# Two weights stored chunk by chunk in device memory for a cross-attention and FFN kernel

**Profiler page.** One profiled execution on the slowest core, in us unless ns is written; L12 is line 12 of the kernel. 1 busy time (PEld: TensorE's weight loads), 2 busy tenths in 40 slices (PEclk: granted clock), 3 DMA queues, 4 the chain that ended last, 5 costly groups with the idle time before them and its releaser, 6 DMA issues.

```text
span 165.7 us, 2059 instructions; the slowest of 8 cores (163.4 to 165.7 us)
## 1 busy us (share of the span) xinstructions
PE 148.6 (90%) x736; PEld 98.2 (59%) x736; DVE 109.7 (66%) x214; ACT 79.1 (48%) x121; POOL 79.7 (48%) x52
## 2 busy tenths in 40 slices
PE   0669886993999999999999999999999989999991
PEld 0537665682888888878864434345433326888890
DVE  0517996143254567777797856758699896699862
ACT  3121478862655322122258968448478962211341
POOL 1002679998660000004993997969849640000081
PEclk9995999999999999999999999999999999999999
DMA  4979998999909996535025000000000002000015
GB/s 129 141 168 365 316 338 210 198 297 163 211 27 232 227 262 210 211 67 191 0 32 229 0 0 0 4 4 0 0 4 2 2 4 67 8 2 0 0 63 190
DMA packets 8976, 18.95 MB, mean 114 GB/s; under 512 B 1394, under 2 KB 2306, under 8 KB 8322
## 3 DMA queue, kind: packets, MB, share of 16 engines
q1 hardware_dynamic: 8642, 17.73, 40.4%
q0 software_dynamic: 320, 1.05, 2.1%
HBM read 11.24 MB, written 1.05 MB: 74 GB/s over the span
## 4 chain that ended last, share of the span: by engine, by line
PE 63%; DMA 15%; POOL 5%; SPq 5%; issue 5%; DVE 3%; ACT 2%; POOLq 0%
PE ps L559 13%; PE ps L410 10%; DMA ctx_sb<-in_ctx,rows_i 10%; PE ps L393 7%; PE ps L395 7%; PE ps L394 7%; PE ps L439 7%; PE ps L429 5%; DMA w_raw<-in_w 5%; PE ps L447 4%; DVE m_run L973 3%; POOL sums L858 3%; SPq L318 3%; POOL ctx_sb L834 2%; SPq L317 2%
## 5 line engine op out<-in xcount | busy, mean ns | idle before, releaser
L973 DVE TENSOR_REDUCE m_run<-ps 128x1 f32<-128x512 f32 x64 | 44.0, 692 | 16.9 <-PE ps L410 16.3
L698 ACT ACTIVATE prob<-ps 128x1024 f32<-128x1024 f32 x32 | 31.3, 1023 | 12.4 <-PE ps L429 12.0
L858 POOL TENSOR_TENSOR sums<-prob 128x2048 f32<-128x2048 f32 x7 | 32.1, 4589 | 10.4 <-ACT prob L698 10.4
L410 PE MATMUL ps<-ks,qs 97*128 97x512 f32 x64 | 26.7, 420 | 0.4 <-DVE m_run L973 0.4
L429 PE MATMUL ps<-qs,ks 99*128 99x512 f32 x64 | 20.3, 411 | 0.0
L410 PEld LDWEIGHTS ps<-ks,qs 97*128 97x128 f32 x64 | 11.9, 187 | 13.7 <-DVE m_run L973 10.1
L841 POOL TENSOR_TENSOR wf_lo<-wf_raw,wf_hi 128x512 fp32r<-128x512 f32 x4 | 5.1, 1291 | 28.4 <-ACT wf_hi L670 28.4
L439 PE MATMUL ps<-prob,vals 128*32 128x512 f32 x128 | 17.0, 604 | 0.0
L899 POOL TENSOR_TENSOR y_out<-y_out,x 128x512 f32<-128x512 f32 x3 | 3.9, 1295 | 23.9 <-ACT y_out L817 23.9
L429 PEld LDWEIGHTS ps<-qs,ks 99*128 99x128 f32 x64 | 11.3, 189 | 6.6 <-ACT prob L698 3.2
L471 PE MATMUL ps<-w_hi 128*128 128x512 f32 x16 | 6.1, 520 | 7.5 <-ACT w_hi L670 7.5
(11 more groups left out here) (135 smaller groups left out, 325.6 us busy)
## 6 DMA issues: line engine op xcount, KB each, us to landing
w_raw<-in_w SPq DMA_DIRECT2D x8, 256.0 KB, 8.0
x_sb<-in_x SPq DMA_DIRECT2D x1, 1024.0 KB, 11.2
wq_raw<-in_wq SPq DMA_DIRECT2D x1, 1024.0 KB, 10.3
wk_raw<-in_wk SPq DMA_DIRECT2D x1, 1024.0 KB
wv_raw<-in_wv SPq DMA_DIRECT2D x1, 1024.0 KB
w_raw<-in_w SPq DMA_DIRECT2D x1, 1024.0 KB, 27.5
qs<-qst_hi SPq DMA_DIRECT2D x4, 256.0 KB, 8.0
ks<-kst_hi SPq DMA_DIRECT2D x4, 256.0 KB, 3.8
```

The costliest lines, as they stand in the source:

```text
L410: M.matmul(ps[:, 4 + turn % 2, :], qs[0:MASK_ROW + 1, h, qt * P:(qt + 1) * P], ks[0:MASK_ROW + 1, h, :], start=True, stop=True).then_inc(n ...
L698: A.activation(prob[:, u % 4, 2 * half:2 * half + 2, :], ps[:, 2 * half:2 * half + 2, :], ACT.Exp, scale=SCALE).then_inc(exp_done, 1)
L858: G.tensor_tensor(sums[:, pair % 2, :, :], prob[:, u % 4, :, :], prob[:, u % 4 + 1, :, :], ALU.add).then_inc(sum_done, 1)
L973: V.tensor_reduce(dst, ps[:, 4 + turn % 2, :], AX, ALU.max).then_inc(nat_done, 1)
```

**Starting point.**

| what | us |
|---|---|
| time, median of 3 runs | 167.29 (166.87 to 169.04) |
| the profiled execution's own time | 167.57 |
| its span, slowest core (8 cores: 163.4 to 165.7) | 165.7 |
| busy in the span: TensorE | 148.6 (90%) |
| busy in the span: VectorE | 109.7 (66%) |
| busy in the span: ScalarE | 79.1 (48%) |
| busy in the span: GpSimd | 79.7 (48%) |
| chain that ended last, share of TensorE | 63% |
| chain that ended last, share of DMA | 15% |
| median time to landing of a 256 KB chunk of w1 or w2 | 8.0 |

**Computes.**

```python
def _layernorm(x, axis=-1, eps=1e-05):
    m = jnp.mean(x, axis=axis, keepdims=True)
    v = jnp.var(x, axis=axis, keepdims=True)
    return (x - m) / jnp.sqrt(v + eps)

# cross-attention: Q = layernorm(x), K = V = ctx; 16 heads of 32
q = _split_heads(Q @ W_q.T + b_q)
k = _split_heads(K @ W_k.T + b_k)
v = _split_heads(V @ W_v.T + b_v)
scores = jnp.einsum('bhqd,bhkd->bhqk', q, k) * scale
scores = jnp.where(mask == 0, -jnp.inf, scores)
attn = jax.nn.softmax(scores, axis=-1)
out = jnp.einsum('bhqk,bhkd->bhqd', attn, v)
...
x = x + out @ W_o.T + b_o

# FFN on layernorm(x): three products in a row, no function between them
h = jnp.einsum('btc,cd->btd', h, weight)        # w1
h = jnp.einsum('btc,cd->btd', h, aux_weight1)   # w2
h = jnp.einsum('btc,cd->btd', h, aux_weight2)   # w3
x = x + jnp.tanh(h + bias)
```

**Patch.** The host stores w1 and w2 as [chunk, partition, column] instead of [partition, chunk, column]. A chunk's transfer then reads 256 KB in one contiguous stretch; before, it read 128 pieces of 2 KB that begin 8 KB apart. What is written in SBUF, the order of the transfers and the semaphores are the same.

```diff
@@ -314,8 +314,8 @@
             for kc in range(KC):
                 if kc == 2:
                     sp.dma_start(x_sb[:, :, :], x.rearrange("(t p) d -> p t d", p=P)).then_inc(x_in, 16)
-                sp.dma_start(w1_raw[:, kc, :], w1[:, kc, :]).then_inc(w12_in[kc], 16)
-                sp.dma_start(w2_raw[:, kc, :], w2[:, kc, :]).then_inc(w12_in[kc], 16)
+                sp.dma_start(w1_raw[:, kc, :], w1[kc]).then_inc(w12_in[kc], 16)
+                sp.dma_start(w2_raw[:, kc, :], w2[kc]).then_inc(w12_in[kc], 16)
                 if kc == 0:
                     sp.dma_start(mask_sb[:, :], mask).then_inc(mask_in, 16)
                     sp.dma_start(const[:, :], const_in).then_inc(const_ld, 16)
@@ -1208,7 +1208,7 @@
     bias = [by_row(get["L0_xattn_b_q"]).reshape(KC, P).T, by_row(get["L0_xattn_b_k"]).reshape(KC, P).T, get["L0_xattn_b_v"].reshape(KC, P).T]
     shared = {
         "wq": chunks(by_row(get["L0_xattn_W_q"].T)), "wk": chunks(by_row(get["L0_xattn_W_k"].T)), "wv": chunks(get["L0_xattn_W_v"].T),
-        "wo": chunks(get["L0_xattn_W_o"].T), "w1": chunks(get["L0_ffn_weight"].T), "w2": chunks(get["L0_ffn_aux_weight1"]),
+        "wo": chunks(get["L0_xattn_W_o"].T), "w1": get["L0_ffn_weight"].T.reshape(KC, P, D), "w2": get["L0_ffn_aux_weight1"].reshape(KC, P, D),
         "w3": chunks(get["L0_ffn_aux_weight2"]), "bqkv": _np.ascontiguousarray(_np.concatenate(bias, 1)),
         "bo": get["L0_xattn_b_o"], "fb": get["L0_ffn_bias"], "ident": _np.eye(P, dtype=_np.float32), "constants": constants(),
     }
```

**Effect.** The edit saved 1.5% of the run time.

| | before | after |
|---|---|---|
| time, median of 20 runs each | 167.23 us | 164.83 us |
| ratio of after to before (95% interval) | | 0.985 (0.982 to 0.988) |
| the profiled execution's own time | 167.57 us | 163.77 us |
| its span, slowest core | 165.7 us | 161.9 us |
| ScalarE begins to split the last chunk of w1 and w2 (mean of 8 cores) | 17.90 us | 15.56 us |

The kernel is faster by 1.5%, which is 2.5 us of 167.2 (2.0 to 3.0 by the interval). Some executions of either kernel run in a slower state of the chip; the medians here are of all 20, the ratios in this document of the others alone. The two profiled executions lie 3.8 us apart, more than the medians, so the times inside them are good for where the gain arises and a little too large for how much it is. After L559 nothing more is won: the mean lead is 3.7 us there and 3.6 us at the end.

What follows compares the result with a forecast made beforehand. The prediction took the first 20 us as waiting for loads, with little of their gain reaching the end through the ctx gathers. Gain 0 to 2 us, likeliest 1: 167.3 - 1.0 = 166.3 us, range 164.3 to 168.0.

Steps and rivals of the forecast that it cites:

- Step 1: First 20 us, chunk loads of w1 and w2: if half the gap to 365 GB/s closed, last chunk lands 2 to 3 us earlier.
- Step 2: Issue of the ctx gathers at 20.90 us: at most 0.9 us earlier, about 1 us more if TensorE's passes quicken.
- Step 3: After the last ctx gather is issued: its 16.13 us of transfer stay, in a queue with the other loads.
- Step 4: From 44 us to the end: the work only shifts.
- The feared crowding of adjacent reads: Adjacent reads of eight cores crowd memory; chunks and gathers 3 us later, about 170 us; slower by over 2% given 0.05.

**Why the prediction was right in its direction and too small in its size.**

**The main cause.** The reads of w1 and w2 were slow because the 2 KB pieces of a chunk began 8 KB apart. With adjacent pieces the last chunk is taken up at 15.6 us instead of 17.9 (mean of eight cores), TensorE begins the projection of v 3.7 us earlier in the profiled execution, and the time falls by 1.5% (2.5 us). What stands behind those reads in the queues comes earlier with them: GpSimd issues the first gather of ctx 2.0 us earlier, and TensorE transposes the last gathered tile 3.8 us earlier. The spacing and not the adjacency does it: with one spare chunk in memory, so that pieces begin 10 KB apart, the kernel took 0.979 (0.968 to 0.990) of the time before; with 16 KB between them 1.009 (1.004 to 1.014), slower than before; with 4 KB 0.986 (0.978 to 0.994). Number and size of the packets were the same in all of them. That pieces a power of two apart meet in the same part of the memory, the more so the larger the power, is a reading that fits these numbers; the meeting itself isn't seen in a trace.

**Step 1, part of the slowness is the scattered reads: right.** The prediction supposed that half of the gap to 365 GB/s might close and the last chunk land 2 to 3 us earlier. Core 0 moved 274 GB/s from 8 to 11 us where it had moved 87 (mean of the eight cores 278 where it had been 184), and the last chunk was taken up 2.15 us earlier on it, 2.34 us in the mean. The reason it gave was blurred, though: "side by side instead of 8 KB apart" names two things, and only the second counts.

**Step 2, the gathers of ctx can be issued at most about 2 us earlier: right.** Core 0 issued the first at 19.25 us instead of 20.90, the mean of the cores at 18.90 instead of 20.93. On core 0 they now wait for the list of rows and not for the low parts of w2.

**Step 3, behind the last gather its 16.13 us of transfer stay: wrong, and this is the term that was mis-sized.** The prediction moved the gathers' issue and left their length as it was, though it saw that they travel beside other loads. On core 0 they took 9.8 us to land instead of 13.6 (medians), the longest 10.0 instead of 16.1, and TensorE's waits of 2.6 us for them vanished; in the mean of the eight cores the medians are 11.0 instead of 12.8 us, the longest 12.4 instead of 14.6, the waits 0.1 instead of 1.4. The 16.13 us were no property of the gathers: they shared the DMA engines with the 1 MB loads of wq, wk, wv and w3, all of which were late. Before, the issue of one chunk load held the SyncE queue of core 0 for 3.75 us, so that wq was issued at 11.59 us; after, it is issued at 7.41 us (means of the cores 9.30 and 7.73 us). The load of w3, the last of the four, landed at 39.8 us before and at 35.4 us after (means of eight cores, issue plus time to landing). The first gather is issued 2.0 us earlier in the mean and the last tile is transposed 3.8 us earlier; the 1.8 us between the two are the part that the sum left out. From 25 to 41 us TensorE was busy for 13.1 us before and 15.0 us after (means). With the changed storage but the first gather issued 1.4 us later than before the change, the projection of v still began 1.3 us earlier and the kernel took 0.988 (0.983 to 0.993) of the time before. In that run a delay of 3.4 us cost 2.35 us; by this price some 1.4 of the 3.7 us come through the earlier issue and 2.3 through the emptier queues. Both are rough estimates, as the delay also held up GpSimd's low parts of wq on half of the cores.

**Step 4, from 44 us on the work only shifts: right.** In the profiled executions the mean lead of the cores is 3.7 us at the projection of v and 3.6 us at the end.

**The sum.** The forecast was a gain of 0 to 2 us, likeliest 1; measured are 2.5 (2.0 to 3.0) and 164.8 us, inside the range of 164.3 to 168.0 but near its lower end. The range held because it went 1 us lower than the sum's own 165.3 us, for which no reason was given; to that extent it was luck. The feared crowding of adjacent reads did not come; it is the reads 8 and 16 KB apart that are slow.

**What the slowest core hides.** In the kernel before, the even cores moved 87, 76, 120 and 120 GB/s from 8 to 11 us and their odd neighbours 287, 304, 280 and 195. Each two together had 315 to 400 GB/s; after the change they have 511 to 598. With w1 alone stored by chunks three cores were as quick in the profiled execution as after the whole change (160.8, 160.9 and 161.2 us), the slowest about as slow as before (164.8 us), and the ratio was 1.000 (0.995 to 1.005). Over the timed runs its fastest core gained 1.2 us (162.6 to 161.4), but the mean core only 0.3 and the slowest 0.1: for the measured time a remedy that helps some cores is worth nothing until it helps the last one, and why half of the change helps the mean core so little stays open. The Trainium skill, page "HBM Reference", section "Specifications (TRN2)", says that the two cores of a memory domain share its bandwidth. That one of two neighbours goes short while the other doesn't is in line with a shared memory, but a limit on what the two can have together isn't what held them back: before the change the two moved at most 400 GB/s together in this stretch, after it up to 598. Which of them goes short isn't fixed (with w1 alone it was core 1 of the first two and core 7 of the last two, where before it had been cores 0 and 6).

The Trainium skill, page "DMA: Bandwidth & Descriptors", section "Latency and other measured facts", tells of copies that slow down where the rows lie a large power of two apart (512 KiB and more, with 16 KiB tiles) and that recover with 4 KiB of padding. These runs show a like pattern much further down: at 8 KB with 2 KB pieces, mended for the most part by 2 KB of padding (last chunk at 16.4 us, for 17.9 without it and 15.6 with adjacent pieces). That the channels of the memory are what collides is an inference on the page, and stays one here.

**What stays open.** Whether the conflict is between successive pieces of one DMA engine or between engines. With 2 KB of offset after every eight partitions nothing was won (1.008, 1.003 to 1.014), but the source then had one dimension more, and its first issue took 0.72 us instead of 0.39. Nor is it known why pieces 16 KB apart cost what they do: from 2 to 18 us the cores moved 264 GB/s in the mean, more than with 8 KB (251; with 2, 4 and 10 KB 280, 269 and 273), and yet the last chunk was taken up later (19.5 us for 17.9). Each spacing was profiled once, and the padded tensors are also larger than the others.

**What to carry to other kernels.**

When the DMA engines are busy and the rate is low, look at the spacing of the pieces in memory beside their size: with 2 KB pieces that begin 8 KB apart two neighbouring cores together moved 367 GB/s, with the layout by chunks 555 and with a spare 2 KB per row 515 (means of four pairs, 8 to 11 us). Count such a gain not only by the transfer that is quicker, but also by all that stand behind it in the same queues. And read such a change by the slowest core: with half of the remedy here (w1 alone) three of the eight cores were quick in the profiled execution and the time was as before.

**What the runs showed of the hardware that was not expected.**

- How soon 2 KB pieces land depends on their spacing, and not by its size alone: the last chunk was taken up at 15.6 us with 2 KB, 16.8 with 4 KB, 17.9 with 8 KB, 16.4 with 10 KB and 19.5 with 16 KB.
- With 16 KB the cores part into two groups, with the last chunk at 16.4 to 18.2 us on four cores and at 21.1 to 22.7 us on the other four.
- On core 0 an issue on the SyncE queue took 3.75 us while the transfers ahead of it were slow and 0.71 us when they were quick, for the same load in the same place.
